# An audio tower on one core: three program blocks become one, with MLP pieces in the last conv rounds and the tail's first rounds inside the MLP

## The chip, the cores and the metric

The kernel runs on one core of one Trainium2 chip. The metric is the device time of one execution in microseconds (us). TensorE does the matmuls, VectorE, ScalarE and GpSimd (POOL in the rows) the elementwise work, SyncE (SP) issues most DMAs. Each engine takes its instructions in the order in which they are written; order between engines is made by semaphores.

## The reference

The input `x` is 64 clips of 10240 samples in float32. Cut to what matters:

```
h = relu(cnorm(conv(x, 128 channels, width 10, stride 5)))      # 2048 steps; cnorm: over the channels
h = relu(cnorm(conv(h, width 8, stride 4)))                     # 512
h = relu(cnorm(conv(h, width 4, stride 2)))                     # 256
f = transpose(relu(cnorm(conv(h, width 4, stride 2))))          # 128 steps x 128 channels
z = gelu(gelu(f @ w1 + b1) @ w2 + b2)                           # 128 -> 512 -> 512
imp = sigmoid(z @ w3 + b3) + 1e-5;  imp = imp / sum(imp) * 64   # per clip, over the 128 steps
cs = cumsum(imp);  wmat = pooling weights of 64 bins from cs
h = relu(cnorm(wmat^T f))                                       # 64 x 128, kept as 128 x 64
h = h + attention(layernorm(h));  h = h + experts(layernorm(h)) # 64 wide, hidden 128, 2 layers,
                                                                # one expert of 16 per clip, and a shared one
```

## The kernel before

The program is three blocks, one after the other: `convolutions`, `importance_mlp` and `pool_attend_experts`. At the end of a block all engines meet before the next one begins, and buffers of the next block lie where those of the last one lay. Clips go in 16 groups (`NG`) of four.

**Convs.** After a prologue, rounds `g` = 0 to 18 (`LAST`) run as a pipeline: conv1 of group `g`, conv2 of group `g - 1`, conv3 of group `g - 2`, and the norms of the tiles of the round before. So round 15 is the last with conv1, round 16 has conv2 and conv3, round 17 conv3 alone, and round 18 only norms. A tile is 512 columns. A round goes: `centre` on ScalarE takes a convolution out of its bank (a copy `Y` and a square `sq`), `variances` (L836) sums the squares on TensorE, VectorE makes `vs`, four reciprocals (L683) and, after ScalarE's Sqrt (L513), the parts of `RS` (to L699); `bcast` (L847) spreads these over the channels, VectorE multiplies (L639), ScalarE applies the ReLU (L494) and VectorE splits the result into a high and a low part (L658, L660), with three matmul passes for each product (`PASSES`). In rounds 16 and 17 all broadcasts stand before the convolutions. The weights of the MLP are loaded when conv0 is over.

**MLP.** A unit `i` is one group, 512 columns. Four first-layer chunks (three matmuls each, L1167) are made one unit ahead, four second-layer chunks (twelve matmuls) follow, mixed by `MLP_ORDER`. Each chunk is taken out by a Gelu (L1093) on ScalarE; first-layer results are split by VectorE (L1128, L1130). Chunks take turns in four banks: chunk `n` waits for the gelu of chunk `n - 4`. `logits` (L1177) sums the second layer with `w3`. SP loads the tail's weights at the block's start, and POOL adds the shared expert and the identity to all experts (L1071, L1074). When the logits of the first 32 clips are there, their importance is computed in units 13 and 14 and POOL makes the first four groups' pooling weights. The logits of a half leave in four DMAs.

**Tail.** Rounds -2 to 8 carry two groups at each of four stages: `front` (features turned, pooled over time, normalised), `first` (attention's norm, queries, keys, values), `second` (scores, softmax, attention, residual) and `experts`. A round's order on each engine is written out by hand. Round -2 has only `front`, round -1 `front` and `first`, round 0 `front`, `first` and `second`. The importance of the last 32 clips is at the block's start. `scores` (L1594) and `hidden0` (L1618) contract over 64 rows only:

```python
for q in groups(k, "second"):
    scores(0, q)
for q in groups(k, "second"):
    scores(1, q)
```

Here `scores(one, q)` uses rows `one * 64` to `one * 64 + 63` of the operands.

Of the kernel before, what the change touches and what calls it, by code (L numbers as in the profile page):

```python
# [5 lines left out]
F32 = mybir.dt.float32  # L6
# [7 lines left out]
P = 128  # L14
# [36 lines left out]
W = 2  # L51
# [105 lines left out]

def audio_kernel(nc, a, out):
    with ExitStack() as ctx:

        F = ctx.enter_context(nc.sbuf_tensor("F", [P, B * T3], F32))
        cols = ctx.enter_context(nc.sbuf_tensor("cols", [P, NCOLS], F32))
        ident = ctx.enter_context(nc.sbuf_tensor("ident", [P, P], F32))


        wm_ready = ctx.enter_context(nc.semaphore("wm_ready"))
        halves = [Half(nc, ctx, i) for i in range(2)]
        bank = [ctx.enter_context(nc.psum_tensor(f"bank{i}", [P, 512], F32)) for i in range(8)]
        with ExitStack() as kept:


            weights = [kept.enter_context(nc.sbuf_tensor(*x)) for x in
                       (("W1", [P, 2, DM], F32R), ("raw", [P, (KC + 1) * DM], F32))]
            convolutions(nc, a, ctx, bank, F, cols, ident, weights)
            LG = kept.enter_context(nc.sbuf_tensor("LG", [B, KC, T3], F32))
            b3 = kept.enter_context(nc.sbuf_tensor("b3", [B, 1], F32))
            iota = kept.enter_context(nc.sbuf_tensor("iota", [P, D + 1], F32))
            csT = kept.enter_context(nc.sbuf_tensor("csT", [P, B, 2], F32))
            WM = kept.enter_context(nc.sbuf_tensor("WM", [P, SLOTS, GS, D], F32))
            shared = (LG, b3, iota, csT, WM, wm_ready, halves)  # L180
            tail = TailWeights(nc, ctx, kept)
            importance_mlp(nc, a, ctx, bank, F, cols, ident, shared, weights, tail)
            pool_attend_experts(nc, a, ctx, bank, F, cols, ident, shared, tail, out)


class TailWeights:


    def __init__(self, nc, ctx, kept):
        def sb(name, shape, dt=F32):  # L190
            return kept.enter_context(nc.sbuf_tensor(name, shape, dt))

        self.route = sb("route", [1, B], I32)
        self.wattn = sb("wattn", [P, 3, P])
        self.bv = sb("bv", [P, 2, P])
        self.bo = sb("bo", [P, D])
        self.wi = sb("wi", [P, P])
        self.wo = sb("wo", [P, D])
        self.wx = sb("wx", [P, 2, NE, EW])
        self.wsh = sb("wsh", [P, 2, EW])  # L200
        self.loaded = ctx.enter_context(nc.semaphore("tail_in"))
        self.summed = ctx.enter_context(nc.semaphore("experts_sum"))
# [5 lines left out]
def convolutions(nc, a, outer, bank, F, cols, ident, mlp_weights):  # L208

    W1, raw = mlp_weights  # L210
    raw1, raw2 = raw_weights(raw)
    with ExitStack() as ctx:
        def sb(name, shape, dt=F32, at=None):
            return (at or ctx).enter_context(nc.sbuf_tensor(name, shape, dt))

        def sem(name):
            return outer.enter_context(nc.semaphore(name))


        convs = ctx.enter_context(ExitStack())  # L220
        wc = sb("wc", [P, 2, 16, P], F32R, convs)
        W0 = sb("W0", [P, P], F32R, convs)
        R = sb("R", [P, RSLOTS, T0], F32R, convs)
        selV = sb("selV", [P, 2, VROWS], F32, convs)
        selB = sb("selB", [P, NTILE, P], BF16, convs)
# [129 lines left out]
        def _(pool):  # L355
# [25 lines left out]
            for clip in range(RSLOTS):  # L381
                load(clip)
# [1415 lines left out]
```

## Time and profile before

| | us |
|---|---|
| median of 3 runs (1240.77 to 1241.42) | 1241.35 |
| the profiled execution | 1240.43 |
| its span, first to last instruction | 1238.6 |
| TensorE busy | 1098.2 (89%) |
| VectorE busy | 794.6 (64%) |
| ScalarE busy | 615.7 (50%) |
| POOL busy | 302.4 (24%) |

The granted TensorE clock had a mean of 0.926 of full speed. Times in rows are microseconds from the span's start. Matmul records overlap, as matmuls are pipelined, so a busy TensorE is not one at its peak. A bracket at the end of a row is the idle time before it and what ended that. In a stage table the columns are the stage, its length and then, for TensorE's matmuls, its weight loads, VectorE, ScalarE and POOL, the busy time and the number of instructions; then the granted clock, the share of the DMA engines that was busy, and GB/s.

### The profile page before, as it was taken

To read this page: it belongs to the slowest core of one execution; us is meant where nothing else is said; L and a number is where in the kernel's file an instruction comes from. 1 tells how busy PE (TensorE), PEld (TensorE's weight loads), DVE (VectorE), ACT (ScalarE), POOL (GpSimd) and SP (SyncE) were. 2 spreads that over 40 slices of the span, in tenths; PEclk is the share of its full clock that TensorE was granted. 3 is DMA by queue.
4 is the path that set the end of the run, shared out by engine and by line. 5 is a ranking of instruction groups with operands and counts; after the bars stand their busy time and mean duration, and the time that the engine had idled before them with its cause. 6 is when DMAs were issued, how large, how long until landed. Compare 5 with 4: busy or idle time off the path is not lost. (4 is left out here: it accounts for less than half of the span.)

```text
span 1238.6 us, 16184 instructions
## 1 busy us (share of the span) xinstructions
PE 1098.2 (89%) x5161; PEld 832.0 (67%) x5178; DVE 794.6 (64%) x1781; ACT 615.7 (50%) x1152; POOL 302.4 (24%) x758
## 2 busy tenths in 40 slices
PE   5745999999999999999999965589999996789898
PEld 4634677777767777677776733457777774678786
DVE  5996367666776667766677674653333353799983
ACT  2433456566665666656665542323434442356575
POOL 1453122121212122222222100320000013576731
PEclk9556899999999999999999977689999998799998
DMA  3453111111111111111111100200000000112222
GB/s 123 145 173 94 33 29 29 32 27 27 27 27 36 27 27 27 27 35 28 27 27 27 61 1 0 89 1 1 1 1 2 1 1 21 51 27 62 69 67 56
DMA packets 46226, 48.42 MB, mean 39 GB/s; under 512 B 14683, under 2 KB 43390, under 8 KB 43518
## 3 DMA queue, kind: packets, MB, share of 16 engines
q1 hardware_dynamic: 40498, 29.96, 7.8%
q0 software_dynamic: 5120, 17.31, 5.7%
q8 instruction: 42, 0.69, 0.2%
q14 instruction: 42, 0.34, 0.1%
q10 hardware_dynamic: 524, 0.12, 0.0%
HBM read 25.14 MB, written 13.63 MB: 31 GB/s over the span
## 5 line engine op out<-in xcount | busy, mean ns | idle before, releaser
L789 PE MATMUL bank<-A,wc 128*128 128x512 f32 x1536 | 414.7, 407 | 0.0
L789 PEld LDWEIGHTS bank<-A,wc 128*128 128x128 f32 x1536 | 292.8, 191 | 74.3 <-ACT sq L475 11.7
L629 DVE SCALAR_TENSOR_TENSOR A<-bank,A 128x512 fp32r<-128x512 f32 x256 | 171.5, 681 | 142.4 <-ACT A L462 142.2
L462 ACT ACTIVATE A<-bank 128x512 fp32r<-128x512 f32 x256 | 149.8, 598 | 134.7 <-PE bank L771 130.0
L1167 PE MATMUL bank<-Z,W 128*128 128x512 f32 x768 | 184.4, 396 | 9.7 <-DVE Z L1130 5.8
L1167 PEld LDWEIGHTS bank<-Z,W 128*128 128x128 f32 x768 | 146.8, 192 | 42.8 <-DVE Z L1130 6.6
L1093 ACT ACTIVATE Z<-bank,cols 128x512 f32<-128x512 f32 x128 | 88.1, 690 | 157.2 <-PE bank L1167 156.8
L811 PE MATMUL bank<-A,wc 128*128 128x512 f32 x576 | 157.6, 415 | 2.9 <-DVE A L660 2.9
L473 ACT ACTIVATE Y<-bank,bc 128x512 f32<-128x512 f32 x112 | 77.0, 687 | 128.1 <-PE bank L789 88.2
L771 PE MATMUL bank<-R,W 128*128 128x512 f32 x256 | 107.1, 421 | 33.7 <-DMA R<-scratch 25.5
L811 PEld LDWEIGHTS bank<-A,wc 128*128 128x128 f32 x576 | 111.7, 194 | 28.5 <-DVE A L660 3.4
L1128 DVE CAST Z<-Z 128x512 fp32r<-128x512 f32 x64 | 31.5, 491 | 132.8 <-ACT Z L1093 132.8
L378 POOL DMA_DIRECT2D R<-scratch x64 | 33.9, 529 | 297.0 <-PE bank L771 292.2
L639 DVE TENSOR_TENSOR N<-bank,Y 128x512 f32<-128x512 f32 x112 | 76.8, 688 | 22.8 <-PE bank L847 21.9
L771 PEld LDWEIGHTS bank<-R,W 128*128 128x128 f32 x256 | 49.1, 192 | 62.6 <-DVE wc L624 25.9
L494 ACT ACTIVATE AF<-N,cols 128x512 f32<-128x512 f32 x96 | 78.1, 849 | 21.4 <-DVE N L639 21.4
L475 ACT ACTIVATE sq<-bank,bc 128x512 f32<-128x512 f32 x112 | 76.2, 681 | 0.0
L400 POOL CAST A<-A 128x2 fp32r<-128x2 f32 (+1 forms) x96 | 18.6, 194 | 206.4 <-DVE A L660 206.4
L660 DVE TENSOR_TENSOR A<-AF,A 128x512 fp32r<-128x512 f32 x96 | 66.6, 694 | 3.3
L997 POOL TENSOR_TENSOR cs_less_n<-csT,iota 128x520 f32<-128x520 f32 x16 | 17.2, 1077 | 204.8 <-ACT csT L988 204.8
L683 DVE RECIPROCAL iv<-vs 128x128 f32<-128x128 f32 x72 | 64.7, 927 | 0.1
L847 PE MATMUL bank<-RS,selB 128*128 128x512 bf16 x95 | 39.0, 411 | 26.0 <-DVE RS L699 22.5
(151 smaller groups left out, 1442.1 us busy)
## 6 DMA issues: line engine op xcount, KB each, us to landing
scratch<-S SPq DMA_DIRECT2D x44, 256.0 KB, 2.2
R<-scratch POOLq DMA_DIRECT2D x64, 176.0 KB, 3.3
GW<-wx SPq DMA_DIRECT2D x64, 129.0 KB, 2.2
R<-scratch POOLq DMA_DIRECT2D x64, 88.0 KB, 3.6
xs<-in_xpad SPq DMA_DIRECT2D x1, 2562.5 KB, 9.9
wx<-in_wr SPq DMA_DIRECT2D x1, 2064.0 KB
out<-O SPq DMA_DIRECT2D x16, 128.0 KB, 2.1
wraw<-in_wconv SPq DMA_DIRECT2D x1, 1024.0 KB, 4.9
```

What stands on the lines that cost most here:

```text
L462: nc.scalar.activation(A0[:, slot, 0, r, 1:T1 + 1], P0[r % 2][:, :], ACT.Relu).then_inc(h0_high, 1)
L473: nc.scalar.activation(Y[:, par, row_of(tile), :], src[:, :], ACT.Identity, bias=bias)
L475: nc.scalar.activation(sq[:, square_of(tile, par), :], src[:, :], ACT.Square, bias=bias).then_inc(y_done, 1)
L494: nc.scalar.activation(dst, src, ACT.Relu, scale=cols[:, CG + level - 1:CG + level], bias=cols[:, CN + level - 1:CN + level]).then_inc(rel ...
L629: nc.vector.scalar_tensor_tensor(A0[:, slot, 1, r, 1:T1 + 1], P0[r % 2][:, :], 0.0, A0[:, slot, 0, r, 1:T1 + 1].bitcast(F32), ALU.max, ALU ...
L639: nc.vector.tensor_tensor(N[:, slot, :], RB[norms_par(g, par, n)][:, :], Y[:, 1 - par, row_of(tile), :], ALU.mult)\
L660: nc.vector.tensor_tensor(lo, src, hi.bitcast(F32), ALU.subtract).then_inc(al_done, 1)
L771: nc.tensor.matmul(P0[r % 2][:, :], W0[:, :], R[:, slot, :].rearrange("p (e r q) -> p r e q", e=2 * CHUNKS, r=4)[:, r], start=True, stop=T ...
L789: mm = nc.tensor.matmul(CONV[s % 2][:, :], wc[:, w, tap, :], A0[:, s % 2, x, r, o:o + T1], start=(n == 0), stop=(n == 23))
L811: mm = nc.tensor.matmul(dst[:, :], wc[:, wp, first + tap, :], buf[:, x, psi, cl, o:o + w], start=(n == 0), stop=(n == 11))
L1093: nc.scalar.activation(dst, bank[at][:, :], ACT.Gelu, bias=cols[:, b:b + 1]).then_inc(z_gelu, 1)
L1167: mm = nc.tensor.matmul(bank[at][:, :], lhs, rhs, start=(k == 0), stop=(k == 3 * depth - 1))
```

## The change

All three stages are written as generators or functions of one block, so that no engine meets the others between stages, and the buffers are laid out in one table. Waits for particular work stand where the block's edge stood. Then:

- The MLP's weights are loaded after half of conv0. `W1` is split by VectorE, `W2` by ScalarE (high part, four copies) and VectorE (low part) in round 15; `W2` takes the place of `R`, other MLP buffers that of conv buffers that are done.
- TensorE, ScalarE and VectorE pull steps of the MLP in conv rounds 15 to 18. On TensorE a step is a piece of three matmuls (a second-layer chunk is four pieces), on ScalarE a gelu (with the logits copy after it, where there is one), on VectorE a split.
- Chunks take turns in three banks, not four (`z_bank`), with an order of their own for the first twelve; the logits have one bank. First-layer chunks of unit 0 share one buffer, so each gelu waits for the split of the one before.
- In round 16 conv3 begins after five of the seven broadcasts; pieces stand between the broadcasts of rounds 16 and 17.
- The logits leave by unit (four DMAs each). SP loads the tail's weights after the last ReLU of the convs and after the logits of units 0 and 1.
- The importance of the first half is computed in units 9 and 10.
- The steps of tail rounds -2 and -1 are pulled in units 12 to 14 (`PRIMED`), two at a time. The tail's banks change places. The second half's importance is in tail round 0. The experts' slices are fetched after the last logits.
- `scores` and `hidden0` start with half `q % 2`, so two groups in a row use different halves.
- The turned features have two slots, not four; pooling weights are made in place.

The core of the diff:

```diff
+            tail_steps = tail.tensor(pe)
+            mlp_steps = mlp.tensor(pe, tail_steps)
+            conv.tensor(pe, mlp_steps)
+            for _ in mlp_steps:
+                pass
+            for _ in tail_steps:
+                pass
...
+def pull(steps, n):
+    for _ in range(n):
+        next(steps, None)
...
+            if g >= NG:
+                pull(ahead_steps, 3)
+            if has(g, "batch"):
+                act.wait_ge(iv_done, g * 4)
+                until(act, parts_done, g * 4 - 6)
+                nc.scalar.activation(rs[:, :], iv[:, :], ACT.Sqrt).then_inc(rs_done, 1)
...
+                if not has(g, "next"):
+                    order = relus[:4] + centres[:1] + ahead[:2] + relus[4:5] + ahead[2:3] + relus[5:6] + ahead[3:] + relus[6:] \
+                        + [gelu_ahead] + centres[1:2] + [gelu_ahead] + centres[2:3] + [gelu_ahead] + centres[3:] + [gelu_ahead]
+            elif g == NG:
+                order = [gelu_ahead] * 3 + relus[:5] + [gelu_ahead] + relus[5:] + centres + [gelu_ahead]
+            elif g == NG + 1:
+                order = [gelu_ahead] * 2 + relus[:2] + [gelu_ahead] * 2 + relus[2:] + centres + [gelu_ahead]
...
+            if g >= NG:
+                pull(ahead_steps, 3)
+            if batch:
+                dve.wait_ge(rs_done, g)
...
+            if NG - 1 <= g < LAST:
+                pull(ahead_steps, 5)
...
+            if g >= NG:
+                pull(ahead_steps, 2)
+            if has(g, "batch"):
+                variances(g - 1, 1 - par)
+            if g >= NG:
+                pull(ahead_steps, 10)
...
+            elif conv1_on:
+                pull(ahead_steps, 2)
+                conv3(g, {2: spread_next, 10: spread_next})
+                pull(ahead_steps, 1)
+                conv2(g, 0, {})
+                pull(ahead_steps, 1)
+                conv2(g, 1, {})
+            elif g == NG:
+                for pieces in (0, 1, 1, 1, 1):
+                    spread_next()
+                    pull(ahead_steps, pieces)
+                conv3(g, {4: spread_next, 8: spread_next})
+                pull(ahead_steps, 2)
+                conv2(g, 0, {})
+                conv2(g, 1, {})
+            elif g == NG + 1:
+                for pieces in (0, 3, 3):
+                    spread_next()
+                    pull(ahead_steps, pieces)
+                conv3(g, {})
...
+EARLY_BANKS = (0, 1, 0, 1, 1, 2, 0, 1, 2, 0, 1, 0)
+    return EARLY_BANKS[n] if n < len(EARLY_BANKS) else (n + 1) % 3
...
+PRIMED = {"tensor": {(12, 1): 2, (12, 4): 2, (13, 0): 2, (13, 1): 2, (13, 4): 2, (13, 7): 2, (14, 3): 2, (14, 6): 2},
+          "vector": {(12, 2): 2, (12, 5): 2, (12, 7): 2, (13, 1): 2, (13, 3): 2, (13, 5): 2, (13, 6): 2, (13, 7): 2,
+                     (14, 7): 2},
+          "scalar": {(13, 2): 2, (14, 0): 2, (14, 4): 2}}
...
+            for q in groups(k, "first"):
+                layer_norm(0, H0, q)
+                yield
+            if k == 0:
+                importance_add(nc, dve, half, sb, s)
+            for q in groups(k, "second"):
+                residual(q)
...
+            if k == 0:
+                importance_cumulate(nc, dve, half, sb)
...
+        def scores(turn, q):
+            one = (turn + q) % 2
```

## Rows read from the trace of the kernel before

**Rows 1.** Parts 2 and 5 of the page: busy tenths of TensorE; one gelu.

```profile
PE   5745999999999999999999965589999996789898
...
L1093 ACT ACTIVATE Z<-bank,cols 128x512 f32<-128x512 f32 x128 | 88.1, 690 | 157.2 <-PE bank L1167 156.8
```

**Rows 2.** Busy time by stage: stage, length, engines' busy time (instructions), PEclk, DMA.

```profile
723.04:750.51 27.47, 15.67 (x57) 9.19 (x57) 16.98 (x28) 10.16 (x14) 1.95 (x12) 0.75 0.00 1
750.51:770.71 20.20, 7.76 (x20) 4.19 (x21) 11.50 (x18) 4.19 (x6) 0.76 (x4) 0.59 0.00 0
770.71:782.66 11.95, 1.66 (x3) 0.24 (x3) 7.13 (x10) 2.71 (x4) 0.00 (x0) 0.64 0.00 0
784.18:820.04 35.86, 26.15 (x84) 20.13 (x84) 24.69 (x22) 8.32 (x13) 16.71 (x3) 0.75 0.22 76
834.90:849.74 14.84, 14.84 (x69) 11.30 (x69) 5.33 (x10) 5.89 (x9) 0.00 (x0) 1.00 0.00 0
1045.00:1069.05 24.05, 15.16 (x74) 12.15 (x75) 16.53 (x67) 6.08 (x13) 11.55 (x16) 0.59 0.31 89
1107.33:1128.00 20.67, 18.70 (x149) 16.47 (x148) 19.41 (x88) 12.47 (x38) 13.86 (x17) 1.00 0.25 66
1190.00:1206.95 16.95, 16.14 (x126) 14.73 (x125) 13.01 (x72) 12.13 (x38) 5.50 (x6) 1.00 0.32 84
```

**Rows 3.** Timeline of conv rounds 16 and 17: start, length, engine, line.

```profile
724.40 1.92 PE L836 MATMUL bank<-sq,selV 128*32 128x512 f32 x14 [1.36 <-ACT sq L475]
...
727.11 3.39 DVE L683 RECIPROCAL iv<-vs 128x128 f32<-128x128 f32 x4
730.53 0.63 ACT L513 ACTIVATE rs<-iv 128x512 f32<-128x512 f32 x1 [6.17 <-DVE iv L683]
...
734.11 0.63 PE L847 MATMUL bank<-RS,selB 128*128 128x512 bf16 x1 [7.79 <-DVE RS L699]
...
739.92 10.59 PE L811 MATMUL bank<-A,wc 128*128 128x512 f32 x36
...
765.22 5.49 PE L811 MATMUL bank<-A,wc 128*128 128x512 f32 x12 [2.90 <-DVE A L660]
```

**Rows 4.** Timeline at the start of the tail's block.

```profile
1045.00 1.94 PE L1542 MATMUL bank<-ident,F 128*128 128x128 f32 x8 [5.48 <-PEq L1022]
```

**Rows 5.** Timeline of ScalarE in unit 13 of the MLP.

```profile
1004.24 1.28 ACT L955 ACT_TABLE_LOAD   x1
1005.53 0.40 ACT L955 ACTIVATE imp<-impn,b 32x128 f32<-32x128 f32 x1
```

**Rows 6.** Line 1130 on VectorE (ns: min/median/max), and TensorE's timeline in unit 0.

```profile
L1130 DVE TENSOR_TENSOR Z<-Z x64: 691/693/8601, 789.0 to 1023.4; 128x512 fp32r<-128x512 f32 x64
...
815.38 4.73 PE L1167 MATMUL bank<-Z,W 128*128 128x512 f32 x12 [5.82 <-DVE Z L1130]
```

**Rows 7.** Timeline of VectorE, second half's importance.

```profile
1045.27 1.03 DVE L948 TENSOR_REDUCE impn<-LG 32x128 f32<-32x512 f32 x1
...
1051.77 0.22 DVE L964 TENSOR_SCALAR impn<-imp 32x128 f32<-32x128 f32 x1
...
1052.83 0.42 DVE L972 TENSOR_TENSOR_SCAN cs<-ones,imp 32x128 f32<-32x128 f32 x1
```

**Rows 8.** Chain that ended last: start, length, work.

```profile
1107.10 3.88 DVE Xa L1495 x7
1110.98 0.66 DVE Vt L1468 x2
1111.65 0.61 DVE mx L1474
```

**Rows 9.** Timeline of TensorE in tail round 1.

```profile
1092.04 1.88 PE L1618 MATMUL bank<-XT,wi 64*128 64x256 f32 x8
...
1094.96 1.09 PE L1550 MATMUL bank<-FT,WM 128*64 128x128 f32 x16
...
1107.33 1.92 PE L1594 MATMUL bank<-QK 64*128 64x128 f32 x16
```

More of the change, by code:

```diff
@@ L169, in audio_kernel @@
[L169 to L183, printed above, removed]
@@ L326, in convolutions @@
+        sb = buffers(nc, ctx)
+        bank = [ctx.enter_context(nc.psum_tensor(f"bank{i}", [P, 512], F32)) for i in range(8)]
+        s = Signals(nc, ctx)
+        conv = convolutions(nc, a, sb, s, bank)
+        mlp = importance_mlp(nc, a, sb, s, bank)
+        tail = pool_attend_experts(nc, a, sb, s, bank, out)
         block = ctx.enter_context(nc.Block())
@@ L404, in _ @@
-            borders0(0, 0)
-            def step(g, par):
-                norms = tiles_of(g, norm_tiles, FULLN)
-                if has(g, "conv1"):
-                    for s in range(3):
-                        borders0(g * 4 + (s + 1), (s + 1) % 2)
-                for n in range(len(norms)):
-                    borders(g, n, norms[n])
-                if has(g, "next"):
-                    borders0(g * 4 + 4, 0)
-            each_iteration(pool, step)
+            conv.gpsimd(pool)
+            mlp.gpsimd(pool)
@@ L713, in split_weights @@
-            def split_weights():
-                dve.wait_ge(mlp_in, 32)
-                chain(nc.vector.tensor_copy(W1[:, 0], raw1))
-                nc.vector.tensor_tensor(W1[:, 1], raw1, W1[:, 0].bitcast(F32), ALU.subtract).then_inc(wsetup, 1)
-                count[0] += 1
-            each_iteration(dve, step, split_weights)
+            tail_steps = tail.vector(dve)
+            mlp_steps = mlp.vector(dve, tail_steps)
+            conv.vector(dve, mlp_steps)
+            for _ in mlp_steps:
+                pass
@@ L986, in importance_out @@
+def importance_out(nc, act, half, sb, banks):
     act.wait_ge(half.turned, 2)
-    for s in range(2):
-        nc.scalar.activation(csT[:, half.rows, s], banks[s][:, 0:B // 2], ACT.Copy).then_inc(half.ready, 1)
-def pooling_weights(nc, pool, shared, E, steps, before, q, slot):
-    LG, b3, iota, csT, WM, wm_ready, halves = shared
-    E1, E2, E3 = E
-    c = csT[:, q * GS:(q + 1) * GS, :].rearrange("p b s -> p (b s)")
+    for k in range(2):
+        nc.scalar.activation(sb["csT"][:, half.rows, k], banks[k][:, 0:B // 2], ACT.Copy).then_inc(half.ready, 1)
@@ L1169, in chunk @@
-                mm.then_inc(z_sums, 1)
-            def logits(i, par):
-                pe.wait_ge(z_gelu, mlp_before(i) + mlp_order(i).index((2, KC - 1)) + 1)
-                until(pe, logit_rows, i - 1)
-                for m in range(KC):
-                    row = slice(LSTEP * m, LSTEP * m + 1)
-                    mm = nc.tensor.matmul(bank[4 + par][row, :], cols[:, CW3 + m:CW3 + m + 1], Z2[:, par, m, :],
-                                          start=True, stop=True)
-                mm.then_inc(logit_sums, 1)
@@ L1201, in _ @@
-            mlp_steps(pe, step)
-            logits(NG - 1, (NG - 1) % 2)
+                    piece(n, layer, k, i + 1 if layer == 1 else i, kc)
+                    if kc + 1 == depth:
+                        if j == 0 and i > 0:
+                            logits(i - 1)
+                        if (i, j) == (10, 0):
+                            importance_turn(nc, pe, half, sb, bank[6:8])
+                        pull(tail_steps, PRIMED["tensor"].get((i, j), 0))
+                    yield
```

2457 lines of the change are left out of this document (1296 added, 1161 removed).

## The prediction, made before the result was known

> **What bounds the kernel now.** I read the page's slices first, then a table of busy time by stage, then the timeline of the stretches in which TensorE is not full. The slices show TensorE near 9 in the conv rounds and in the MLP, a hole between them, and another ahead of the tail [rows 1]. The stage table gives them edges [rows 2]: conv rounds 16, 17 and 18 (the drain, in which no conv1 is left) take 27.47, 20.20 and 11.95 us and hold 15.67, 7.76 and 1.66 us of TensorE work, partly at half clock. An MLP unit in its steady state takes 14.84 us, and TensorE is busy through all of it. The tail's first two rounds take 24.05 us at a granted clock of 0.59; a full tail round takes 20.67 us with VectorE busy for 19.41; a late one takes 16.95 us with TensorE busy for 16.14.
>
> The drain is a chain of latencies [rows 3]: variances on TensorE at 724.40, VectorE's reciprocals, ScalarE's Sqrt at 730.53, four small VectorE operations, the broadcast at 734.11, and only at 739.92 the next convolutions. TensorE stood 7.79 us before that broadcast. So the drain costs latency, the MLP costs TensorE throughput, and work of the second fits into the holes of the first, as long as it does not lengthen the chain.
>
> **The sum** is made against the profiled span, 1238.6 us; the execution's own time, 1240.43, is 1.83 more and lies 0.9 under the median of 1241.35. I follow TensorE from the end of conv round 15 (723.04) to the first scores of tail round 0 (1069.05): 346.0 us, namely 61.1 of drain and block edge (to 784.18), 255.4 of MLP (to 1039.52), 5.5 of block edge [rows 4] and 24.05 of tail rounds -2 and -1.
>
> *MLP pieces in rounds 15 to 18.* A unit is 4 first-layer chunks of one piece and 4 second-layer chunks of four pieces, so 20 pieces: 0.74 us each with its share of the logits. The pulls on TensorE are 4, 18, 18 and 12 pieces: 52, or 2.6 units. Left are 13.4 x 14.84 = 198.9 us. The start of the MLP from nothing (35.86 us from 784.18 to 820.04 [rows 2] for 28 pieces, worth 20.7) is gone but for its POOL part, below.
>
> What the pieces cost in the drain:
> - Round 15: four pieces are 3.0 us of a full TensorE. The third waits for the first gelu. ScalarE reaches that gelu behind four copies of W2 (no row; a gelu of the same size takes 0.69 [rows 1]), the round's relus and one table load (1.28 [rows 5]); the second gelu waits for the split of the first, as both use one buffer, and VectorE comes to it after its own splits and the W2 differences. I read about 4 us of waiting out of this: +7.0, bounds 3.0 and 10.
> - Round 16: the first pull is two pieces ahead of the variances, and they need the last gelu and split of unit 0. That gelu stands behind the last centring: some 1.3 us of centring, 0.69 of gelu, 1.07 of split (a unit's 5.33 us of VectorE are five splits [rows 2]), so about 3.1 us before the pieces, then 1.5 of pieces. The variances start 4.6 us after the convolution and not 1.36: +3.2. Sqrt comes behind three gelus and a load, 0.7 late, and two splits stand ahead of VectorE's next operation: +1.6 in all. Given back: the third convolution no longer waits for all seven broadcasts, and its 36 matmuls (10.59 us, a part at half clock [rows 3]) run in about 8 (a unit's 68 matmuls in 14.84 us are 0.22 each), less 1.5 for two pieces between. Net +3.4, bounds 0 and 9.
> - Round 17: the variances are not delayed. Sqrt waits for three gelus, the logits copy and a load. The third gelu's chunk comes 5 us after the variances, behind six pieces and the logits, while the reciprocals are done after 4.2: +3.6 with the load; one gelu stands ahead of the first relu, +0.5 at the convolution; its 12 matmuls (5.49 [rows 3]) give back 2.8 at full clock. Net +1.3, bounds -3 and 6.
> - Round 18: Sqrt as in round 17, against the block edge saved: +1.6 to where TensorE is free.
> - TensorE still has gaps of 2 to 4 us ahead of broadcasts, after which some pieces run at half clock: +3, bounds 0 and 14 (half of all 52 pieces at 0.53 us more each, as 12 matmuls of 4.73 us below are four pieces of 1.18 against 0.65).
> Drain: 61.1 + 16.3 = 77.4.
>
> *Table loads.* In the trace a switch is 1.28 us and nothing more: the load at 1004.24 is followed by the Sigmoid at 1005.53 [rows 5]. Gelu and Sqrt now alternate, seven loads in four rounds, of which I count three on the path. The Trainium skill (ScalarE: Activation LUTs, What ACT_TABLE_LOAD costs) adds a drain of about 1.38 us to each switch; by that rule the sum would be about 4 us higher. Here the measured row decides.
>
> *The expert sums on POOL.* They are moved, not removed: SP now issues their loads after the last relu of the convs and behind two units' logit rows. While POOL's long additions ran, a VectorE subtraction took 8.60 us where such a one takes 0.69, TensorE stood 5.82, and its next 12 matmuls took 4.73 [rows 6], 2.1 more than at full clock: 7.9 in all. They will fall into units 3 and 4. Whether the next unit's splits are already made decides the size; bounds 0 and 12, I take 6.0.
>
> *Tail rounds -2 and -1 inside units 12 to 14.* All 16 TensorE steps of these rounds are pulled there. TensorE was busy 15.16 us at clock 0.59 [rows 2]: 8.9 at full clock, which is the price, as TensorE is full there. VectorE (16.53 us) and ScalarE (6.08) have room: of three units' 44.5 us the MLP uses 16 and 18. If a step found its input late, TensorE would stop; each is placed a chunk or more behind its producer, so I add nothing. With 1.3 for the last gelu and logits the MLP is 198.9 + 6.0 + 8.9 + 1.3 = 215.1, and 0.2 leads to the first scores. Both block edges and the 24.05 us are gone.
>
> Stretch: 77.4 + 215.1 + 0.2 = 292.7 against 346.0: **-53.3**.
>
> *Second half's importance in tail round 0.* It was done in rounds -2 and -1. Its addition (1.03 us [rows 7]) now stands in VectorE's queue ahead of the residual, +1.25 with two memsets. Its cumulation (five operations from 1051.77 to 1053.25, 1.5 us [rows 7]) stands at the end of VectorE's round, TensorE's turn waits for it, and the scores of round 1 are behind that turn. In the kernel before, the scores ran under VectorE's norms and VectorE went straight from values to maxima [rows 8]. So the cumulation, a turn of 0.5 and three quarters of 1.92 us of scores [rows 9] become visible, and the transposes and evictions behind them by about as much as the queue slips: +6.5 in all, bounds 3 and 11. The one table load more (Exp, Sigmoid, Exp, where it was Sigmoid, Exp) lies under VectorE's work.
>
> *Alternating halves.* Scores are 16 passes in 1.92 us, hidden0 8 passes in 1.88 [rows 9]. Pooling, which changes between column halves at each matmul, needs 1.09 for 16. Full overlap would save some 0.9 each per round; nothing saved is the other bound. But the new order changes half only between groups (AAAA BBBB BBBB AAAA where it was AAAA AAAA BBBB BBBB), so there is one more border a round, worth at most a pass: 0.1 and 0.2. In rounds 0 to 5 the chain runs through VectorE (Xa, Vt, mx [rows 8]), where this is hidden. Three late rounds and the last remain: -0.5.
>
> Two slots instead of four for the turned features, pooling weights made in place, and the expert slices fetched after the last logits cost nothing: each is needed a round later.
>
> Sum: 1238.6 - 53.3 + 6.5 - 0.5 = 1191.3, plus 1.83: **1193 us**.
>
> **Rivals.**
> - *The drain does not stretch* (12%). Pieces and gelus fit into the gaps: of the 16.3 only 3.0 is left, and the full clock gives 4 more: 1176. For it: TensorE's idle time in the three rounds is over 30 us. Against: the pull ahead of the variances and the gelus ahead of Sqrt are on the chain by their place in the queues.
> - *The drain stays at half clock* (14%). At 0.53 us more for each of 52 pieces, less the 3 counted, +25: 1218. For it: clocks of 0.59 to 0.75 there. Against: the holes are now mostly filled.
> - *The halves run side by side and TensorE bounds the tail* (4%). 1.8 us in each of 9 rounds: 16 less, 1177. Against: the VectorE chain. The Trainium skill (TensorEngine Tiling, Theoretical Speedup) gives up to two times for 64 rows; the pooling row agrees for column halves; no row here shows it for row halves.
> - *Three banks stop the MLP* (6%), the one that ends on the other side. Chunks now take turns in three banks, not four, so a second-layer chunk waits for the gelu three chunks back, with two first-layer chunks (1.5 us) as cover against a gelu of 0.69. If gelus came 1.9 us beyond that cover at both such places of a unit, 13.4 units would lose 51 us: no gain from there on, slower beyond. At 2.3 us it costs 62, and the time is 1255. ScalarE's 5.89 us in a unit of 14.84 speak against it, and so does TensorE's order, which puts the two short chunks where they are needed.
> - The forecast itself 64%, with a range of its own from 1183 to 1204.
>
> The range goes from the first rival to somewhat under the second: 1177 to 1211. Faster by over 0.2% (what a measurement of this kernel can tell from no change) 93%, within it 2%, slower 5%.
>
> **What would show it.** After: units of about 14.84 us; TensorE's wait for the first broadcast of round 16, 7.79 before, falling to 2 or 3; the first scores near 1016; no gap between MLP and tail; 20.67 us rounds unchanged and some 6 us more between tail rounds 0 and 1. I am wrong if units grow, if round 16 takes over 40 us, or if a primed step stops TensorE for microseconds.

## The result: 1205.8 us against 1241.4, and the profile after

The changed kernel takes 1205.8 us (median of four runs, 1204.8 to 1207.7) against 1241.38 for the kernel before, a ratio of 0.971 (95% interval 0.968 to 0.973). The profiled execution took 1204.8 us with a span of 1203.0, and the forecast was 1193 with a span of 1191.3. So the direction and the range held, and 11.7 us are missing; the time lies just above the 1183 to 1204 that the forecast gave to its own case, and the first scores come at 1025.59 and not near 1016.

Busy time by stage of the kernel after: stage, length, TensorE's matmuls, weight loads, VectorE, ScalarE, POOL, granted clock. The first four stages are the ends of conv rounds 15 to 18; then come the rest of the MLP and tail round 0, and last one steady MLP unit, the unit with the longest primed steps and a full tail round.

```profile
721.40:729.10 7.70, 7.70 (x29) 5.77 (x27) 4.21 (x8) 2.53 (x4) 0.00 (x0) 0.84 0.00 1
729.10:760.00 30.90, 24.88 (x111) 17.57 (x113) 23.01 (x40) 17.69 (x24) 2.01 (x12) 1.00 0.00 1
760.00:783.60 23.60, 20.10 (x84) 13.52 (x84) 15.54 (x26) 12.41 (x17) 0.76 (x4) 0.93 0.00 0
783.60:798.62 15.02, 10.76 (x48) 6.66 (x47) 8.76 (x14) 6.31 (x9) 0.00 (x0) 1.00 0.00 1
798.62:1025.40 226.78, 212.54 (x990) 160.36 (x991) 105.43 (x193) 85.26 (x133) 46.08 (x35) 0.96 0.04 13
1025.59:1051.62 26.03, 11.61 (x95) 9.10 (x91) 22.51 (x92) 10.08 (x22) 13.87 (x16) 0.87 0.27 77
...
870.44:885.29 14.85, 14.85 (x69) 11.29 (x68) 5.34 (x10) 5.87 (x9) 0.00 (x0) 1.00 0.01 2
...
977.67:996.85 19.18, 18.13 (x101) 13.67 (x101) 15.22 (x51) 6.86 (x11) 8.71 (x9) 1.00 0.01 2
...
1072.13:1092.82 20.69, 18.79 (x150) 16.52 (x149) 19.43 (x88) 12.47 (x38) 13.88 (x17) 0.92 0.24 65
```

The reader is to see three things. The drain is now mostly full: round 16 holds 24.88 us of TensorE work in 30.90 at full clock where it held 15.67 in 27.47 at 0.75 [rows 2]. The steady unit and the full tail round are what they were, 14.85 and 20.69 us. The MLP after the drain took 226.8 us, with 14 us more of length than of TensorE work.

Set against the forecast's terms (forecast, measured):

| stretch | forecast | measured |
|---|---|---|
| start of the drain (721.40), against before (723.04) | 0 | -1.6 |
| drain, to the broadcast of round 18 | 77.4 | 77.2 |
| MLP after it, to the first scores | 215.3 | 227.0 |
| first scores to the end, against the 169.55 of before | +6.0 | +7.9 |

The differences, -1.6, -0.2, +11.7 and +1.9, add up to the 11.7 us (rounded). The first is no finding: kernels with the same code up to there reach the third MLP piece between 720.28 and 722.28 us. And 721.40 is an estimate of where round 15 would have ended without pieces; no row ends there. By the variances of round 15, which come 1.83 us earlier than before (689.82 against 691.65), it would be 721.2, so the first two lines hold to some 0.2 us.

The drain's timeline on TensorE in the kernel after, the rows that answer to [rows 3]: the two pieces ahead of the variances of round 16, the variances, and the first broadcasts of rounds 16 and 17 and what follows that of round 18.

```profile
732.27 1.63 PE L1363 MATMUL bank<-A,R 128*128 128x512 f32 x6 [3.17 <-DVE A L1321]
733.83 1.92 PE L986 MATMUL bank<-sq,selV 128*32 128x512 f32 x14
...
744.63 0.38 PE L997 MATMUL bank<-RS,selB 128*128 128x512 bf16 x1 [1.87 <-DVE RS L836]
...
773.83 0.38 PE L997 MATMUL bank<-RS,selB 128*128 128x512 bf16 x1 [3.06 <-DVE RS L836]
...
798.62 2.85 PE L1363 MATMUL bank<-A,R 128*128 128x512 f32 x6 [4.26 <-DVE RS L836]
```

The wait for the broadcast of round 16 fell from 7.79 to 1.87 us. In rounds 17 and 18 TensorE still waits 3.06 and 4.26.

The MLP lost most of its time in one place: where POOL adds the shared expert and the identity to the expert weights (the sums, below). The kernel after, POOL from 817 us, then VectorE, then TensorE with the logits that begin and end the unit:

```profile
817.58 8.61 POOL L1246 TENSOR_TENSOR wx<-wx,wsh 128x2064 f32<-128x2064 f32 x2 [36.48 <-DMA route<-in_route]
826.27 8.45 POOL L1249 TENSOR_TENSOR wx<-wx,ident 128x4096 f32<-128x4096 f32 x1
...
818.28 3.84 DVE L1319 CAST A<-sq 128x512 fp32r<-128x512 f32 x1 [1.93 <-ACT sq L1275]
822.15 4.59 DVE L1321 TENSOR_TENSOR A<-sq,A 128x512 fp32r<-128x512 f32 x1
826.66 8.35 DVE L1319 CAST A<-sq 128x512 fp32r<-128x512 f32 x1
835.04 0.69 DVE L1321 TENSOR_TENSOR A<-sq,A 128x512 fp32r<-128x512 f32 x1
...
811.44 1.04 PE L1376 MATMUL bank<-Y,cols 128*1 128x512 f32 x8
835.79 4.91 PE L1363 MATMUL bank<-A,R 128*128 128x512 f32 x12 [12.07 <-DVE A L1321]
840.63 1.04 PE L1376 MATMUL bank<-Y,cols 128*1 128x512 f32 x8
```

Three VectorE operations in a row, which take 0.43, 0.69 and 0.43 us elsewhere, end 0.3, 0.6 and 0.3 us behind the three POOL additions (the first two share a row; the first of them ends at 821.83). Two splits of the running unit were still to be made, the next unit's chunks need them, and TensorE stood 12.07 us. From logits to logits it is 29.19 us, 14.3 more than 14.85. In the kernel before two operations were held, for 3.46 (no row) and 8.60 us, and TensorE stood 5.82 [rows 6].

### The profile page after: what moved, and what is told of

Same layout as the page of the kernel before. It is cut to its first block, busy times and chain, and to the rows that moved or that the text cites. A ratio compares the mean times of both kernels' runs of the same rounds, so it can differ in the third digit from the quotient of the medians.

```text
span 1203.0 us, 16284 instructions
## 1 busy us (share of the span) xinstructions
PE 1080.7 (90%) x5159; PEld 814.9 (68%) x5178; DVE 801.0 (67%) x1786; ACT 625.0 (52%) x1163; POOL 306.4 (25%) x758
## 4 chain that ended last, share of the span: by engine, by line
PE 67%; DVE 21%; ACT 5%; issue 4%; DMA 1%; POOL 1%; ACTq 0%; another core or an unknown queue 0%; DVEq 0%; POOLq 0%
PE bank L937 26%; PE bank L1363 16%; PE bank L961 11%; PE bank L919 5%; DVE Xa L1651 3%; PE bank L986 3%; DVE A L759 2%; PE bank L997 2%; DVE st L1589 2%; DVE ps L728 2%; PE bank L1376 1%; DVE A L1319 1%; DVE red L715 1%; DVE mv L1593 1%; DVE rr L827 1%
## 5 line engine op out<-in xcount | busy, mean ns | idle before, releaser
L937 PEld LDWEIGHTS bank<-A,wc 128*128 128x128 f32 x1536 | 292.4, 190 | 74.1 <-ACT sq L583 11.7
L1363 PE MATMUL bank<-A,R 128*128 128x512 f32 x768 | 189.2, 400 | 19.8 <-DVE A L1321 15.2
L1363 PEld LDWEIGHTS bank<-A,R 128*128 128x128 f32 x768 | 146.5, 192 | 52.0 <-DVE A L1321 12.5
L1275 ACT ACTIVATE Y<-bank,cols 128x512 f32<-128x512 f32 x64 | 44.0, 688 | 137.3 <-PE bank L1363 137.1
L1319 DVE CAST A<-sq 128x512 fp32r<-128x512 f32 x64 | 40.9, 639 | 111.7 <-ACT sq L1275 111.6
L769 DVE TENSOR_TENSOR N<-bank,Y 128x512 f32<-128x512 f32 x112 | 76.8, 688 | 25.0 <-PE bank L997 23.6
L1483 POOL TENSOR_TENSOR sd<-sd,power 128x4 f32<-128x4 f32 (+1 forms) x48 | 43.8, 917 | 104.4 <-DVE sd L1596 102.2
L1275 ACT ACTIVATE sq<-bank,cols 128x512 f32<-128x512 f32 x64 | 43.9, 689 | 25.8 <-PE bank L1363 23.4
```

Source lines behind the costliest of these rows:

```text
L769: nc.vector.tensor_tensor(N[:, slot, :], RB[norms_par(g, par, n)][:, :], sums_of(1 - par, tile), ALU.mult)\
L937: mm = nc.tensor.matmul(CONV[s % 2][:, :], wc1[:, w, tap, :], A0[:, s % 2, x, r, o:o + T1], start=(n == 0), stop=(n == 23))
L1275: nc.scalar.activation(dst, bank[z_bank(n)][:, :], ACT.Gelu, bias=cols[:, b:b + 1]).then_inc(z_gelu, 1)
L1363: mm = nc.tensor.matmul(bank[z_bank(n)][:, :], lhs, rhs, start=(kc == 0 and at == 0), stop=(kc == depth - 1 and at == 2))
```

## The experiments

Ten kernels were run. Each is the kernel after with the edit shown, unless it says otherwise. Beside the last two the kernel before took 1245.7 us, which lowers their ratios by some 0.003 against the others. In the order told:

| kernel | median, us | ratio to before (95%) |
|---|---|---|
| after | 1205.8 | 0.971 (0.968 to 0.973) |
| expert sums in 16 pieces | 1196.3 | 0.963 (0.961 to 0.966) |
| expert weights loaded last | 1197.4 | 0.963 (0.961 to 0.965) |
| tail loads earlier | 1206.2 | 0.971 (0.969 to 0.973) |
| no MLP pieces in the drain | 1232.1 | 0.993 (0.992 to 0.995) |
| tail rounds -2, -1 not primed | 1218.1 | 0.982 (0.980 to 0.983) |
| no alternation of halves | 1206.1 | 0.972 (0.970 to 0.974) |
| importance turned later | 1205.1 | 0.970 (0.969 to 0.972) |
| one gelu ahead of Sqrt | 1189.5 | 0.958 (0.956 to 0.959) |
| 16 pieces, and new order in rounds 15, 16 | 1190.3 | 0.957 (0.954 to 0.960) |
| all that helped | 1178.8 | 0.947 (0.944 to 0.950) |

### Why the sums on POOL cost 14 us

**Expert sums in 16 pieces.**

```diff
-            nc.gpsimd.tensor_tensor(wx[:, part], wx[:, part], shared_part, ALU.add).then_inc(tail_summed, 1)
+            for e in range(0, NE, 4):
+                shared_part = wsh[:, part, :].unsqueeze(1).broadcast_to([P, 4, EW])
+                nc.gpsimd.tensor_tensor(wx[:, part, e:e + 4], wx[:, part, e:e + 4], shared_part, ALU.add)\
+                    .then_inc(tail_summed, 1)
...
+        for e in range(0, 2 * NE, 4):
+            nc.gpsimd.tensor_tensor(mats[:, e:e + 4], mats[:, e:e + 4],
```

> The three long expert sums on POOL (two of 4.3 us, one of 8.45 us) are cut into sixteen of about 1.06 us; nothing else is changed. Theory (a VectorE operation that meets a POOL operation ends only when that one ends, so three VectorE operations in a row were held for 3.8, 4.6 and 8.4 us and the next unit of the MLP found its splits unmade): each held operation now costs about 1 us, the MLP unit with the sums takes 15 to 17 us where it took 29.2, TensorE's gap of 12.07 us is gone, and the time is about 1193 us (12 less than the changed kernel's 1205). Rival A (what counts is that POOL and VectorE share memory for 17 us, however it is cut): the unit stays at 27 us or more and the time at 1203 to 1206. Rival B (the gap comes from the transfer of the expert weights, which is in flight just before): also unchanged.

Measured: 1196.3 us (1193.6 to 1198.7), 9.5 less where 12 was expected; the two units that meet the sums take 15.76 and 16.26 us from logits to logits (812.10, 827.86, 844.12), 2.3 above two steady units. POOL and the held operations on VectorE, with the pieces:

```profile
817.65 11.21 POOL L1247 TENSOR_TENSOR wx<-wx,wsh 128x516 f32<-128x516 f32 x8 [36.71 <-DMA route<-in_route]
828.95 11.15 POOL L1252 TENSOR_TENSOR wx<-wx,ident 128x512 f32<-128x512 f32 x8
...
818.93 1.36 DVE L1322 CAST A<-sq 128x512 fp32r<-128x512 f32 x1 [1.93 <-ACT sq L1278]
820.33 1.58 DVE L1324 TENSOR_TENSOR A<-sq,A 128x512 fp32r<-128x512 f32 x1
```

The sums begin at the same place and last longer (22.5 us where they lasted 17.1), and still 12 of the 14 us are gone from the unit. Rivals A and B fall: it is the length of one POOL operation that counts. The two engines now take turns, one operation each.

**Expert weights loaded last, and tail loads earlier.** Two kernels that leave POOL's operations as they are and move their start.

```diff
-        for dst, name in ((wx[:, :, :, :], "wr"), (wsh[:, :, :], "ws"), (wattn[:, :, :], "attn"),
+        for dst, name in ((wsh[:, :, :], "ws"), (wattn[:, :, :], "attn"),
...
+                          (wx[:, :, :, :], "wr")):
```

> The load of the expert weights (2 MB) is issued last of SP's nine loads instead of first, about 4.4 us later; POOL's three sums keep their length. Theory (the size of the stall is set by where in a unit VectorE's splits meet the long additions): the sums start some 4 us later in the unit, after its fourth split, the next splits meet only the end of the last long sum, and the unit that took 29.2 us takes 15 to 19; time 1193 to 1197. Rival (the sums cost their 14 us wherever they fall): the unit stays at 27 to 31 us and the time at 1203 to 1207.

```diff
-        logit_rows_out(0)
-        logit_rows_out(1)
...
-        for i in range(2, NG):
+        for i in range(NG):
             logit_rows_out(i)
```

> The nine loads are issued ahead of the logit rows of units 0 and 1, about 5 us earlier; the sums keep their length. Theory (the place in the unit sets the size): the sums begin about 1 us into the unit, its first split is met by the first of them, three VectorE operations are held again but the last of them is let go some 5 us earlier against the unit's end: the unit takes 20 to 24 us where it took 29.2; time 1196 to 1201. Rival (14 us wherever they fall): 27 to 31 us, 1203 to 1207.

Measured: 1197.4 and 1206.2 us. First VectorE's held operations with the weights last (the sums begin at 821.76), then TensorE's wait:

```profile
822.01 4.62 DVE L1312 TENSOR_TENSOR wc<-F,wc 128x512 fp32r<-128x512 f32 x1
830.23 0.79 DVE L1320 CAST A<-sq 128x512 fp32r<-128x512 f32 x1 [3.60 <-ACT sq L1276]
831.05 8.60 DVE L1322 TENSOR_TENSOR A<-sq,A 128x512 fp32r<-128x512 f32 x1
...
842.90 4.44 PE L1364 MATMUL bank<-A,R 128*128 128x512 f32 x12 [3.21 <-DVE A L1322]
```

And with the loads earlier (the sums begin at 813.12):

```profile
815.04 2.61 DVE L1317 CAST A<-sq 128x512 fp32r<-128x512 f32 x1 [7.47 <-ACT sq L1273]
817.68 4.62 DVE L1319 TENSOR_TENSOR A<-sq,A 128x512 fp32r<-128x512 f32 x1
822.23 8.40 DVE L1317 CAST A<-sq 128x512 fp32r<-128x512 f32 x1
...
833.53 4.65 PE L1361 MATMUL bank<-A,R 128*128 128x512 f32 x12 [8.90 <-DVE A L1319]
```

The unit takes 19.73 us with the weights last and 25.76 with the loads earlier, against 29.19. So the place of the sums in the unit sets the price, from 4.9 to 14.3 us for the same work, as the theory has it. Its sizes are less good: 19.73 lies above the 15 to 19 expected, 25.76 between the 20 to 24 of the theory and the 27 to 31 of the rival, and the median with the loads earlier, 1206.2, lies where the rival had it. By the profiles the earlier start gains 2.6 us (1200.4 against 1203.0 of span; 3.4 in the unit, less 0.9 by which this drain ended later), but the profiled execution was the fastest of four, 1202.2, and the others took 1206.2 to 1206.6. That the price depends on the place rests on the units of the profiles and on the time with the weights last.

### What the parts of the change are worth

**No MLP pieces in the drain.** All pulls in conv rounds 15 to 18 are set to nothing, and conv2's wait for nine gelus goes with them.

```diff
-                pull(ahead_steps, 10)
+                pull(ahead_steps, 0 * 10)
```

> No MLP piece is pulled into conv rounds 15 to 18; the MLP starts from nothing when the convs are done, still in one block. Theory (the 52 pieces of 2.6 units fill holes of the drain and lengthen it by 16 us): the drain falls from 77 to about 58 to 62 us, the MLP is longer by 38.6 us for the 2.6 units and by about 10 to 15 for its start, in all 30 to 38 us more, 1235 to 1243: most of the change's gain is gone. Rival (the gain comes from merging the blocks and from the primed tail, the pieces only move work from the MLP to the drain): 5 us more or less, 1200 to 1210. The sums on POOL come earlier against the MLP here, which can change their stall of 14 us by several us either way.

Measured: 1232.1 us, 26.3 more. The broadcast of round 16 waits 7.38 us again, and TensorE's MLP begins at 781.16, some 60 us after the point from which the drain is counted:

```profile
732.79 1.03 PE L995 MATMUL bank<-RS,selB 128*128 128x512 bf16 x2 [7.38 <-DVE RS L836]
...
781.16 4.18 PE L1361 MATMUL bank<-Fp,W 128*128 128x512 f32 x9 [1.93 <-DVE Fp L1326]
```

The pieces carry most of the gain, and the rival falls. The size lies under the 30 to 38 expected; 3.3 us of the difference are the sums, whose unit takes 25.93 us here.

**Tail rounds -2 and -1 not primed** (`PRIMED` left empty).

```diff
-PRIMED = {"tensor": {(12, 1): 2, (12, 4): 2, (13, 0): 2, (13, 1): 2, (13, 4): 2, (13, 7): 2, (14, 3): 2, (14, 6): 2},
...
+PRIMED = {"tensor": {}, "vector": {}, "scalar": {}}
```

> Tail rounds -2 and -1 are not taken into the last MLP units; each engine runs them after its last MLP step. Theory (they cost TensorE 9 us at full clock inside units it fills, and stood as 24 us of their own before): units 12 to 14 go back to 14.9 us (9 us less), a stretch of 20 to 25 us with TensorE mostly idle comes between the last logits and the first scores, and the time grows by 11 to 16 us, to 1216 to 1221. Rival (these rounds are bound by the same VectorE and ScalarE latencies wherever they stand, and stretch the units by as much): within 3 us of 1205.

Measured: 1218.1 us, 12.3 more; units 12 to 14 take 14.84, 14.96 and 14.85 us where they took 16.98, 19.18 and 17.50, and 21.3 us lie between the last logits (1015.73) and the first scores (1037.04). As expected. What the merging of the blocks is worth without pieces and without primed rounds, no run shows.

**No alternation of halves.**

```diff
-            one = (turn + q) % 2
+            one = turn
```

The same edit is made in `hidden0`. 

> The alternation of the halves is undone: scores and hidden0 begin with the lower half for every group again. My forecast put it at 0.5 us of the whole, 0.1 to 0.2 a late round. Theory now (scores fell from 1.92 to 1.53 us and hidden0 from 1.88 to 1.49 a round, but VectorE sets the rounds): scores back at 1.92 and hidden0 at 1.88, rounds 1 to 5 stay at 20.5 to 20.7, the stretch from the scores of round 1 to the end grows by 0 to 1.5 us, the time by as much (1205 to 1207). Rival (TensorE's part of a round is on the path): 0.8 us in each of nine rounds, 7 us more, 1212.

Measured: 1206.1 us, not to be told from the kernel after by time. By the profile, the scores of full rounds take 1.92 us again, these rounds 20.66 to 20.68, and first scores to end is 178.74 us where it was 177.41. Of these 1.3 us only 0.8 belong to the alternation: they lie between the scores of rounds 1 and 2 (21.31 us against 20.51, and 20.51 or 20.52 in seven other kernels that alternate and leave the turn of the importance where it is). The rest lies behind the last scores, where kernels with the same tail scatter from 31.1 to 32.0 us. The 0.8 is in one place, the scores behind the turn of the importance, which run at a granted clock of 0.50, without alternation and with it:

```profile
1052.16 3.34 PE L1764 MATMUL bank<-QK 64*128 64x128 f32 x16
```
```profile
1051.62 2.55 PE L1764 MATMUL bank<-QK 64*128 64x128 f32 x16
```

The size is as expected; the rival's 7 us are not there. What the alternation does on TensorE is seen in the kernel after: first the timeline's row for the scores of round 2.

```profile
1072.13 1.53 PE L1764 MATMUL bank<-QK 64*128 64x128 f32 x16
```
Then a window over their first half, busy times of that line alone:

```profile
1072.10:1072.85 0.75, 0.72 (x8) 0.53 (x8) 1.00 0.68 144
```

Eight passes take 0.72 us, where half of the sixteen of before [rows 9] took 0.96.

**Importance turned later.**

```diff
-            if k == 0:
-                importance_turn(nc, pe, half, sb, bank[W:2 * W])
...
+            if k == 1:
+                importance_turn(nc, pe, half, sb, bank[W:2 * W])
```

It stands behind `scores(1, q)` now. 

> TensorE's turn of the second half's importance is put behind the scores of tail round 1 instead of ahead of them (the scores need nothing of it). Theory (in round 0 TensorE waits 10.8 us for VectorE's cumulation with the scores of round 1 queued behind that wait, so VectorE then waits 2.94 us for scores): the scores run under VectorE's norms, VectorE's wait for them is under 0.5 us, and the step from the first scores to VectorE's next maxima falls by 2.5 to 3; time about 1202. Rival (the waits behind, transposes and evictions that need the turn, then end last): VectorE waits for the turned features instead, 0 to 1 us gained.

Measured: 1205.1 us, a time that does not tell it from the kernel after. VectorE of the kernel after, from the cumulation's last step on:

```profile
1050.24 0.97 DVE L1152 TENSOR_TENSOR_SCAN cs<-ones,imp 32x128 f32<-32x128 f32 x1
1054.14 0.69 DVE L1630 TENSOR_REDUCE mx<-bank 128x4 f32<-128x512 f32 x1 [2.94 <-PE bank L1764]
```
The same in this kernel:

```profile
1051.85 0.97 DVE L1152 TENSOR_TENSOR_SCAN cs<-ones,imp 32x128 f32<-32x128 f32 x1
1052.85 0.69 DVE L1630 TENSOR_REDUCE mx<-bank 128x4 f32<-128x512 f32 x1
...
1055.73 0.69 DVE L1602 COPY FT<-bank 128x512 f32<-128x512 f32 x1 [1.20 <-PE bank L1709]
```

The wait of 2.94 us is gone, as the theory said, and a part comes back as the rival said: VectorE waits 1.20 us for the turned features. From the first scores to those of round 2 it is 44.54 us where it was 46.54: 2.0 less, between theory and rival. The time does not show it: this run reached its first scores 1.6 later than the profile of after, which is the spread of the runs up to the MLP, and took 0.7 more behind its last scores.

### What the drain still holds

**One gelu ahead of Sqrt** in rounds 17 and 18, on ScalarE and VectorE.

```diff
             if g >= NG:
-                pull(ahead_steps, 3)
+                pull(ahead_steps, 3 if g == NG else 1)
...
-                order = [gelu_ahead] * 2 + relus[:2] + [gelu_ahead] * 2 + relus[2:] + centres + [gelu_ahead]
+                order = [gelu_ahead] * 4 + relus[:2] + [gelu_ahead] * 2 + relus[2:] + centres + [gelu_ahead]
+            elif g == LAST:
+                order = [gelu_ahead] * 2 + relus
```

> In conv rounds 17 and 18 one gelu instead of three stands ahead of ScalarE's Sqrt (and one MLP step instead of three ahead of VectorE's use of it); the other two follow behind. Theory (the Sqrt of round 17 ends 3.8 us after the reciprocals and that of round 18 5.8 us after, because the gelus wait for TensorE's pieces): the waits of TensorE for the broadcasts, 3.06 and 4.26 us, fall by 2 to 3 each, or by less where a piece ahead of the broadcast needs one of the gelus put back; time 1200 to 1203. Rival (the pieces ahead of the broadcast need those gelus, so TensorE stops on them and the broadcast comes no sooner): 0 to 2 us slower.

Measured: 1189.5 us, 16.3 less, far outside what was expected. ScalarE in round 17 of the kernel after, where VectorE's reciprocals end at 766.66:

```profile
768.41 0.69 ACT L1275 ACTIVATE sq<-bank,cols 128x512 f32<-128x512 f32 x1
769.12 1.28 ACT L632 ACT_TABLE_LOAD   x1
770.42 0.63 ACT L632 ACTIVATE rs<-iv 128x512 f32<-128x512 f32 x1
```
With one gelu ahead:

```profile
766.14 0.69 ACT L1279 ACTIVATE Y<-bank,cols 128x512 f32<-128x512 f32 x1 [3.31 <-PE bank L1367]
766.85 1.28 ACT L632 ACT_TABLE_LOAD   x1
768.14 0.63 ACT L632 ACTIVATE rs<-iv 128x512 f32<-128x512 f32 x1
```

TensorE of the same kernel: the broadcasts of rounds 17 and 18 and the unit with the sums.

```profile
771.32 0.60 PE L1001 MATMUL bank<-RS,selB 128*128 128x512 bf16 x2
...
792.42 0.39 PE L1001 MATMUL bank<-RS,selB 128*128 128x512 bf16 x1 [1.30 <-DVE RS L838]
...
835.32 4.26 PE L1367 MATMUL bank<-A,R 128*128 128x512 f32 x12 [3.21 <-DVE A L1325]
```

The waits fell from 3.06 and 4.26 us to nothing and 1.30, as the theory has it, and the first logits behind the drain come at 805.01 where they came at 811.44: 6.4 us, or 7.2 counted from the third MLP piece of round 15. The rest, 9.6 us in the unit, is the sums: they begin at 814.23, 9.2 us behind these logits where it was 6.1, and their unit takes 19.55 us and not 29.19. The expectation had left out that an earlier end of the drain moves the sums in the unit.

**Sixteen pieces, and a new order in rounds 15 and 16.** The sums in pieces stay, so that this cannot happen again.

```diff
-            if g >= NG:
+            if g > NG:
                 pull(ahead_steps, 2)
             if has(g, "batch"):
                 variances(g - 1, 1 - par)
             if g >= NG:
-                pull(ahead_steps, 10)
+                pull(ahead_steps, 12 if g == NG else 10)
...
                 conv3(g, {2: spread_next, 10: spread_next})
-                pull(ahead_steps, 1)
                 conv2(g, 0, {})
                 pull(ahead_steps, 1)
                 conv2(g, 1, {})
+                pull(ahead_steps, 1)
```

> With the expert sums in sixteen pieces (so that their stall cannot move), TensorE's order is changed at two places of the drain: in conv round 15 the third and fourth MLP piece come one convolution later, and in conv round 16 the two pieces ahead of the variances come behind them. Theory (my forecast's terms for rounds 15 and 16: the third piece waits for the first gelu, the two pieces wait for the last split of unit 0 and hold the variances, on which the whole round hangs): the wait of 3.33 us in round 15 and that of 3.17 us ahead of the variances go, the broadcasts of round 16 come 5 to 7 us earlier, and the time is 4 to 7 us under that of the sixteen pieces alone (1196 us, span 1192). Rival (the later pieces wait as long at their new places, since the drain is bound by TensorE's work once pieces fill it): within 2 us of it.

Measured: 1190.3 us, 6.0 under the sixteen pieces alone, 4.6 by the spans. Of the wait of 3.33 us 0.51 is left and that of 3.17 is gone; the variances wait 2.19 us for their own squares and run at half clock behind it:

```profile
727.88 3.52 PE L986 MATMUL bank<-sq,selV 128*32 128x512 f32 x14 [2.19 <-ACT sq L583]
741.18 0.38 PE L997 MATMUL bank<-RS,selB 128*128 128x512 bf16 x1 [1.37 <-DVE RS L836]
```

The broadcasts come 4.3 us earlier (745.49 with the pieces alone), under the 5 to 7 expected, and so do the first logits; 0.6 of it this run had already at the variances of round 15 (690.25 against 690.85), so the edit gave 3.7. The theory holds in its direction, the rival does not.

**All that helped.** The edits of the last kernel, of one gelu ahead (in round 16 too) and of the later turn, and the sums in 32 pieces.

> All that helped together, as a version that may beat both kernels: expert sums in thirty-two pieces of about 0.5 us, the later order of pieces in conv rounds 15 and 16, one gelu instead of three ahead of every Sqrt of the drain, and the turn of the second half's importance behind the scores of tail round 1. By the single runs: from 1205.8, the sums 12 to 13 less, the order 4 to 7 less, the gelus 6 to 7 less in rounds 17 and 18 and 0 to 2 in round 16, the turn 1 to 2 less: 1177 to 1183. Rival (the drain has a floor set by TensorE's own work, so the order and the gelus do not add): 1185 to 1190.

Measured: 1178.8 us, 27 under the changed kernel and 5% under the kernel before; the edits add. The sums now run through three units, here the first two of them:

```profile
801.15:816.10 14.95, 14.95 (x69) 11.30 (x68) 6.21 (x10) 5.89 (x9) 6.34 (x9) 1.00 0.40 153
816.10:830.95 14.85, 14.85 (x69) 11.29 (x68) 8.95 (x10) 5.88 (x9) 14.77 (x19) 1.00 0.00 1
```

With pieces of half a microsecond the stall is gone altogether: TensorE is busy through both units, and through the third (14.95 us).

## Why the prediction was right, and where it missed

*The bound.* The drain costs latency, the MLP costs TensorE throughput, and work of the second fits into the holes of the first: the kernel without pieces in the drain is 26.3 us slower, which shows it. The rival in which the drain does not stretch is out, with 77.2 us against 61.1. The rival in which it stays at half clock is out too, as the granted clock in rounds 16 to 18 is 1.00, 0.93 and 1.00; the first six matmuls behind round 18's wait still took 2.85 us, where six take 1.5 to 1.7 at full clock.

*The drain's sum*, 77.4 against 77.2, round by round: 15 is 7.7 longer (forecast 7.0), 16 takes 30.9 (30.9), 17 takes 23.6 (21.5), 18 with what was the block edge 15.0 (15.1), and 3.0 were added for a cold clock in no round in particular. The causes named were the right ones: the wait for the first gelu is 3.33 us, the order in rounds 15 and 16 costs 3.7 at the broadcasts, the Sqrt of round 17 comes 3.8 behind the reciprocals (forecast 3.6), and the gelus ahead of it cost some 7 in rounds 17 and 18 together. Round 17 is 2.1 over. A cause that the forecast did not name is argued, not shown: three pieces stand ahead of the third broadcast, and VectorE, in the kernel after, waits for that broadcast with the splits that conv3 needs queued behind:

```profile
777.77 0.69 DVE L769 TENSOR_TENSOR N<-bank,Y 128x512 f32<-128x512 f32 x1 [2.45 <-PE bank L997]
```

From the first broadcast to conv3 6.8 us pass here (773.83 to 780.64), 4.9 in the kernel without pieces, and 6.05 with one gelu ahead, where the same pieces stand in the same place and their nine matmuls take 2.5 us. In the kernel after these take 3.2, at a granted clock of 0.68. So some 0.8 us of the excess is the cold clock; where the rest of the 3.0 for it went was not taken apart, and that the sum fits to 0.2 us is partly luck.

*Table loads.* The Sqrt follows the load of 1.28 us with nothing between (769.12 and 770.42), so the row was the right choice, and the drain that the Trainium skill adds (ScalarE: Activation LUTs, What ACT_TABLE_LOAD costs) is not in this trace either.

*The MLP's units.* 14.85 and 14.95 us with three banks against 14.84 with four: the rival with the three banks is out. The primed steps added 9.0 us to three units (53.66 against three of 14.9), forecast 8.9, with one wait of 1.05. The wait for the last gelu, the last logits and the step to the first scores took 1.75, forecast 1.5. Some 3 us are many small ones: the first matmuls behind the drain at half clock, 0.7 in the unit with the first half's Sigmoid, and 14.9 for 14.84.

*The step that missed* is the expert sums on POOL. They were taken at 6.0 us with a bound of 12, and cost 14.3. The forecast had the mechanism, that VectorE is held, and the question that decides it ("whether the next unit's splits are already made"), but it took the one held subtraction that the row of before shows [rows 6] as the pattern. Here three in a row were held, one for each POOL operation, because two splits were open when the sums began; that the bound was too low follows from the same count, as three POOL operations of 17.1 us in all can hold the splits for nearly as long. The two moved starts (19.73 and 25.76 us) and the pieces (no stall at 0.5 us) show both halves of it. The Trainium skill (SBUF — State Buffer, SBUF: two separate sides) has the ports that the two engines share as a lock held for a whole instruction, with the other engine blocked until its end; the trace agrees, with 8.35 us for a copy of 0.43, let go 0.3 us behind the addition of 8.45.

*Round 0 of the tail.* The second half's importance costs 9.2 us (178.74 us from first scores to end without alternation, 169.55 before; the step from the first scores to the next grew by as much, from 16.80 to 26.00), forecast 6.5, within its bounds of 3 and 11. On VectorE it is the addition with its memsets (1.3), the cumulation (2.2, not 1.5: POOL's pooling weights run under it, and the scan took 0.97 where it took 0.42 [rows 7]) and the wait for scores behind the turn (2.94); the last was confirmed by the later turn, which took it away. From VectorE's maxima of round 0 to those of round 1 it is 27.04 us where it was 20.33, and these three make up nearly all of the difference. Of the 2.8 us behind, 1.6 lie between the maxima of round 1 and the scores of round 2 (17.99 against 16.44 us), where VectorE waits for turned features and for ScalarE, and 0.8 are those that alternation saves.

*Alternation.* That VectorE hides it in full rounds was right. The mechanism was not: the forecast counted borders between halves and found one more, worth 0.1 and 0.2 us. Scores and hidden0 each fell by 0.39 in a full round (1.92 to 1.53, 1.88 to 1.49). Nor was the place: its 0.5 us, which are not added up from these terms, were to come in the late rounds, but a late round from scores to scores takes 16.94 us with alternation and 16.93 without, and the 0.8 us came behind the turn of the importance.

## What to carry to other kernels

Work of a stage bound by throughput, cut fine and pulled into a stage bound by latency, can pay well: here 52 pieces, 38.6 us of a full TensorE, made the kernel 26.3 us faster. What it costs is decided by which piece stands ahead of a link of the chain: variances first, Sqrt before the gelus that can wait. A long POOL operation held one VectorE operation until its end each time they met, so its price is not a number but a question of where in VectorE's loop it lands; cut into pieces as short as VectorE's own operations, it no longer stopped TensorE. When one edit moves the start of such an operation, its effect on that is part of the edit's price.

## What the runs showed of the hardware

Passes overlap more when two groups in a row use different halves of the array: eight passes in 0.72 us against 0.96. Whether the matmuls themselves run side by side, or the weight loads of one half under the matmuls of the other, no run separates. The Trainium skill (TensorEngine Tiling (Array Packing), Theoretical Speedup) gives up to two times for 64 rows; the trace shows 1.33 in this stretch and 1.25 over all sixteen passes (1.92 to 1.53). And VectorE and POOL took turns where POOL's additions met VectorE's copies and subtractions: the sixteen pieces took 1.2 to 1.65 us each and 22.5 together, and the VectorE operations 1.0 to 1.6 where they take 0.43 and 0.69, one between two pieces.
